# Feed-forward stage: the second norm inside the chunk loop, one chunk behind, with scale and shift of both norms on GpSimd

### What does this kernel compute?

```python
def _layernorm(x, g, b):
    mu = jnp.mean(x, axis=-1, keepdims=True)
    var = jnp.var(x, axis=-1, keepdims=True)
    return (x - mu) * jax.lax.rsqrt(var + EPS) * g + b
...
x = _layernorm(query + attn_out, ln1_g, ln1_b)
ffn = jax.nn.gelu(x @ W1 + b1, approximate=False) @ W2 + b2
return _layernorm(x + ffn, ln2_g, ln2_b)
...
x = x + _L0_xattn_ref(_layernorm(x, axis=-1), ...)
x = x + _L0_attn_ref(_layernorm(x, axis=-1), ...)
```

### What was edited?

The second loop is gone. Its work for chunk c-1 is done inside the first loop: after the statistics of a chunk VectorE works out its variances (4 tiles at a time), ScalarE takes the square root after it has copied the transposed next chunk, VectorE corrects the root and normalises in place in X1, GpSimd multiplies by ln2_g and adds ln2_b, and VectorE adds into X and takes statistics. The scale, shift and b2 of the first norm move from VectorE to GpSimd. VectorE's order in the loop is now: normalise of c+1 (first norm), second norm of c-1, add-up with statistics and variances of c, closing of c-1.

```diff
@@ -42,7 +42,7 @@
 SCALE = float(HD) ** -0.5
 EPS = 1e-5
 MASKED = -float(2 ** 100)
-NORMS = ("A", "F1", "F2", "M", "U", "B", "C", "V")
+NORMS = ("A", "F1", "M", "U", "B", "C", "V")
 TOP = 30.0
 
 
@@ -244,32 +244,40 @@
         def take_stats(big, t):
             return nc.vector.bn_stats(stats[:, bass.ds(t, 1), :].rearrange("p a s -> p (a s)"), tile_of(big, t))
 
+        def variance(dve, ts, ready):
+
+            st = lambda k: stats[:, ts, k]
+            n = lambda k: nt[:, k, ts]
+            dve.drain()
+            nc.vector.tensor_tensor(n(0), st(1), st(4), ALU.add)
+            nc.vector.tensor_tensor(n(1), st(1), st(4), ALU.subtract)
+            nc.vector.tensor_tensor(n(2), st(2), st(5), ALU.add)
+            dve.drain()
+            nc.vector.tensor_scalar(mean[:, ts], n(0), 0.5, None, ALU.mult)
+            nc.vector.scalar_tensor_tensor(n(3), n(1), 0.25, n(1), ALU.mult, ALU.mult)
+            nc.vector.tensor_scalar(n(4), n(2), 1.0 / D, EPS, ALU.mult, ALU.add)
+            dve.drain()
+            nc.vector.tensor_tensor(n(2), n(4), n(3), ALU.add)
+            dve.drain()
+            nc.vector.reciprocal(n(0), n(2)).then_inc(ready, 1)
+
+        def correct_root(dve, ts):
+
+            n = lambda k: nt[:, k, ts]
+            nc.vector.tensor_tensor(n(0), n(1), n(1), ALU.mult)
+            dve.drain()
+            nc.vector.tensor_tensor(n(0), n(0), n(2), ALU.mult)
+            dve.drain()
+            nc.vector.tensor_scalar(n(0), n(0), -0.5, 1.5, ALU.mult, ALU.add)
+            dve.drain()
+            nc.vector.tensor_tensor(rstd[:, ts], n(1), n(0), ALU.mult)
+            dve.drain()
+
         def moments_vector(dve, tag):
 
-            v_ready, r_ready, nth = s("var_ready"), s("root_ready"), NORMS.index(tag) + 1
-            st = lambda k: stats[:, :, k]
-            dve.drain()
-            nc.vector.tensor_tensor(nt[:, 0, :], st(1), st(4), ALU.add)
-            nc.vector.tensor_tensor(nt[:, 1, :], st(1), st(4), ALU.subtract)
-            nc.vector.tensor_tensor(nt[:, 2, :], st(2), st(5), ALU.add)
-            dve.drain()
-            nc.vector.tensor_scalar(mean[:], nt[:, 0, :], 0.5, None, ALU.mult)
-            nc.vector.scalar_tensor_tensor(nt[:, 3, :], nt[:, 1, :], 0.25, nt[:, 1, :], ALU.mult, ALU.mult)
-            nc.vector.tensor_scalar(nt[:, 4, :], nt[:, 2, :], 1.0 / D, EPS, ALU.mult, ALU.add)
-            dve.drain()
-            nc.vector.tensor_tensor(nt[:, 2, :], nt[:, 4, :], nt[:, 3, :], ALU.add)
-            dve.drain()
-            nc.vector.reciprocal(nt[:, 0, :], nt[:, 2, :]).then_inc(v_ready, 1)
-            dve.wait_ge(r_ready, nth)
-
-            nc.vector.tensor_tensor(nt[:, 0, :], nt[:, 1, :], nt[:, 1, :], ALU.mult)
-            dve.drain()
-            nc.vector.tensor_tensor(nt[:, 0, :], nt[:, 0, :], nt[:, 2, :], ALU.mult)
-            dve.drain()
-            nc.vector.tensor_scalar(nt[:, 0, :], nt[:, 0, :], -0.5, 1.5, ALU.mult, ALU.add)
-            dve.drain()
-            nc.vector.tensor_tensor(rstd[:], nt[:, 1, :], nt[:, 0, :], ALU.mult)
-            dve.drain()
+            variance(dve, slice(0, TILES), s("var_ready"))
+            dve.wait_ge(s("root_ready"), NORMS.index(tag) + 1)
+            correct_root(dve, slice(0, TILES))
 
         def moments_scalar(act, tag):
             act.wait_ge(s("var_ready"), NORMS.index(tag) + 1)
@@ -826,8 +834,8 @@
 
 
         def ffn():
-            Z = {n: s(f"F_{n}") for n in ("x_ready", "tr_done", "xT_ready", "up_done", "h_ready", "down_done",
-                                          "n_done", "g_done")}
+            Z = {n: s(f"F_{n}") for n in ("n1_ready", "x_ready", "x1_ready", "tr_done", "xT_ready", "up_done",
+                                          "h_ready", "down_done", "var_ready", "root_ready", "n2_ready", "y_ready")}
             UP = (1, 2)
             DN = (3, 4)
 
@@ -841,8 +849,22 @@
                 for c in (CHUNKS - 2, CHUNKS - 1):
                     chunk(c, c % 2)
 
+            def chunks_peeled(eng, chunk):
+
+                chunk(0, 0)
+                with eng.Fori(0, (CHUNKS - 2) // 2) as i:
+                    for q in (1, 0):
+                        chunk(2 * i + 2 - q, q)
+                chunk(CHUNKS - 1, (CHUNKS - 1) % 2)
+
+            def is_first(c):
+                return isinstance(c, int) and c == 0
+
             def is_last(c):
                 return isinstance(c, int) and c == CHUNKS - 1
+
+            def tiles(c):
+                return slice(TPC * c, TPC * (c + 1)) if isinstance(c, int) else bass.ds(TPC * c, TPC)
 
             def tensor(pe):
                 loaded_late(pe)
@@ -886,10 +908,17 @@
                                              ).then_inc(Z["h_ready"], 1)
                     if not is_last(c):
                         evacuate(c + 1)
+                    if not is_first(c):
+                        root(c - 1)
+
+                def root(c):
+                    act.wait_ge(Z["var_ready"], c + 1)
+                    nc.scalar.activation(nt[:, 1, tiles(c)], nt[:, 0, tiles(c)], ACT.Sqrt
+                                         ).then_inc(Z["root_ready"], 1)
 
                 evacuate(0)
-                chunks(act, chunk)
-                moments_scalar(act, "F2")
+                chunks_peeled(act, chunk)
+                root(CHUNKS - 1)
 
             def rows(name):
                 return rows_in[name][:].unsqueeze(1).to_broadcast([P, TPC, D])
@@ -899,66 +928,81 @@
                 moments_vector(dve, "F1")
 
                 def prepare(c, q):
-                    x = x1s[:, q, :, :]
+                    if not (isinstance(c, int) and c < 2):
+                        dve.wait_ge(Z["x1_ready"], c - 1)
+                        dve.wait_ge(Z["tr_done"], c - 1)
                     for k in range(TPC):
-                        normalised(X1, TPC * c + k, x1s[:, q, k, :])
-                    dve.drain()
-                    nc.vector.tensor_tensor(x, x, rows("ln1_g"), ALU.mult)
-                    dve.drain()
-                    nc.vector.tensor_tensor(x, x, rows("ln1_b"), ALU.add).then_inc(Z["x_ready"], 1)
-                    dve.drain()
-                    nc.vector.tensor_tensor(X1[:, bass.ds(TPC * c, TPC), :], x, rows("b2"), ALU.add)
-                    dve.drain()
+                        last = normalised(X1, TPC * c + k, x1s[:, q, k, :])
+                    last.then_inc(Z["n1_ready"], 1)
+
+                def add_up(c, q):
+                    zs = X1[:, tiles(c), :]
+                    dve.wait_ge(Z["x1_ready"], c + 1)
+                    dve.wait_ge(Z["down_done"], c + 1)
+                    nc.vector.tensor_tensor(zs, zs, PS[:, DN[q], :].rearrange("p (k d) -> p k d", d=D), ALU.add)
+                    dve.drain()
+                    for k in range(TPC):
+                        take_stats(X1, TPC * c + k)
+                    variance(dve, tiles(c), Z["var_ready"])
+
+                def second_norm(c):
+                    dve.wait_ge(Z["root_ready"], c + 1)
+                    correct_root(dve, tiles(c))
+                    for k in range(TPC):
+                        last = normalised(X1, TPC * c + k, tile_of(X1, TPC * c + k))
+                    last.then_inc(Z["n2_ready"], 1)
+
+                def close(c):
+                    dve.wait_ge(Z["y_ready"], c + 1)
+                    x = X[:, tiles(c), :]
+                    nc.vector.tensor_tensor(x, x, X1[:, tiles(c), :], ALU.add)
+                    dve.drain()
+                    for k in range(TPC):
+                        take_stats(X, TPC * c + k)
 
                 def chunk(c, q):
                     if not is_last(c):
                         prepare(c + 1, 1 - q)
-                    zs = X1[:, bass.ds(TPC * c, TPC), :]
-                    dve.wait_ge(Z["down_done"], c + 1)
-                    nc.vector.tensor_tensor(zs, zs, PS[:, DN[q], :].rearrange("p (k d) -> p k d", d=D), ALU.add)
-                    dve.drain()
-                    for k in range(TPC):
-                        take_stats(X1, TPC * c + k)
+                    if not is_first(c):
+                        second_norm(c - 1)
+                    add_up(c, q)
+                    if not is_first(c):
+                        close(c - 1)
 
                 prepare(0, 0)
-                chunks(dve, chunk)
-                moments_vector(dve, "F2")
-
-                def close(c, q):
-                    x = x1s[:, q, :, :]
-                    dve.wait_ge(Z["g_done"], c + 1)
-                    nc.vector.tensor_tensor(x, x, rows("ln2_b"), ALU.add)
-                    dve.drain()
-                    xr = X[:, bass.ds(TPC * c, TPC), :]
-                    nc.vector.tensor_tensor(xr, xr, x, ALU.add)
-                    dve.drain()
-                    for k in range(TPC):
-                        take_stats(X, TPC * c + k)
-
-                def open_(c, q):
-                    for k in range(TPC):
-                        last = normalised(X1, TPC * c + k, x1s[:, q, k, :])
```

(89 more changed lines are left out.)

### What did one profiled run look like?

One profiled execution on the slowest core, in us unless ns is written; L12 is line 12 of the kernel. 1 busy time (PEld: TensorE's weight loads), 2 busy tenths in 40 slices (PEclk: granted clock), 3 DMA queues, 4 the chain that ended last, 5 costly groups with the idle time before them and its releaser, 6 DMA issues.

```text
span 2277.4 us, 54867 instructions
## 1 busy us (share of the span) xinstructions
PE 1774.1 (78%) x20051; PEld 1085.0 (48%) x20084; DVE 1426.8 (63%) x2455; ACT 898.8 (39%) x1878; POOL 689.0 (30%) x468
## 2 busy tenths in 40 slices
PE   2999978158779778778665499939999989985496
PEld 1777755113323323323224277726676656664374
DVE  4766665747988898898963344555555556663233
ACT  2555544046456456456332133314343333331132
POOL 0111100215544544545435533311111022322232
PEclk9999989668778779879775599969999989995598
DMA  4000030000000000000001111130000300000113
GB/s 116 17 14 16 14 123 0 0 0 0 1 0 1 0 0 0 0 0 0 0 0 40 58 50 51 46 86 16 16 14 14 125 3 0 0 1 19 39 50 98
DMA packets 81411, 58.67 MB, mean 26 GB/s; under 512 B 12797, under 2 KB 74005, under 8 KB 81072
## 3 DMA queue, kind: packets, MB, share of 16 engines
q1 hardware_dynamic: 73632, 42.79, 6.6%
q0 software_dynamic: 6656, 12.70, 1.7%
q10 hardware_dynamic: 1040, 2.10, 0.3%
HBM read 41.70 MB, written 16.89 MB: 26 GB/s over the span
## 4 chain that ended last, share of the span: by engine, by line
PE 62%; DVE 14%; DVEq 10%; issue 6%; POOL 3%; ACT 3%; DMA 2%; SPq 0%; POOLq 0%; ACTq 0%
DVEq L1270 6%; PE PS L476 6%; PE PS L1455 5%; DVE hs L1274 5%; PE PS L1474 4%; PE PS L1071 4%; PE PS L513 3%; PE PS L481 3%; PE PS L520 2%; PE PS L1025 2%; PE PS L503 2%; DVE dBx L1265 2%; PE PS L1464 2%; POOL rows_by_expert L1706 2%; PE PS L434 2%
## 5 line engine op out<-in xcount | busy, mean ns | idle before, releaser
L1071 PE MATMUL PS<-hC,ident 128*128 128x512 f32 x512 | 327.9, 774 | 126.7 <-POOL hC L1308 102.9
L1308 POOL TENSOR_TENSOR hC<-hs,Cb 128x1024 f32<-128x1024 f32 x128 | 297.4, 2324 | 369.6 <-DVE hs L1274 338.8
L1274 DVE TENSOR_TENSOR_SCAN hs<-dA,dBx 128x1040 f32<-128x1040 f32 x128 | 369.5, 2887 | 44.9 <-ACT dA L1173 28.2
L813 POOL TENSOR_TENSOR qexp<-qT,mask 128x512 f32<-128x512 f32 (+1 forms) x96 | 127.5, 1328 | 733.5 <-DVE qT L618 459.0
L1071 PEld LDWEIGHTS PS<-hC,ident 128*128 128x128 f32 x512 | 112.3, 235 | 269.0 <-POOL hC L1308 146.1
L630 DVE TENSOR_REDUCE negm<-PS 128x8 bf16<-128x1024 f32 (+1 forms) x160 | 195.0, 1219 | 57.4 <-PE PS L434 52.4
L1173 ACT ACTIVATE dA<-delta,Aneg 128x512 f32<-128x512 f32 x256 | 170.0, 712 | 98.7 <-DVE hs L1274 67.3
L1265 DVE TENSOR_TENSOR dBx<-u,PS 128x1024 f32<-128x1024 f32 x128 | 154.0, 1203 | 32.6 <-PE PS L1083 29.7
L775 ACT ACTIVATE pT<-PS 128x512 f32<-128x512 f32 x192 | 107.4, 594 | 164.8 <-PE PS L481 102.9
L1659 DVE TENSOR_TENSOR zs<-PS,b1b 128x512 f32<-128x512 f32 x112 | 77.4, 691 | 123.0 <-PE PS L1455 115.8
L476 PE MATMUL PS<-qexp,kT 32*128 32x256 f32 x1024 | 144.9, 400 | 3.9 <-ACT pT L772 1.6
(11 more groups left out here) (272 smaller groups left out, 3388.6 us busy)
## 6 DMA issues: line engine op xcount, KB each, us to landing
ctxb<-in_ctx SPq DMA_DIRECT2D x64, 128.0 KB, 2.1
E_W<-in_ffn_W SPq DMA_DIRECT2D x32, 256.0 KB, 5.6
xin<-rows_by_expert SPq DMA_DIRECT2D x112, 65.0 KB, 1.8
b1b<-in_ffn_b SPq DMA_DIRECT2D x2, 2048.0 KB, 10.7
yb<-rows_by_token_U SPq DMA_DIRECT2D x16, 256.0 KB, 4.8
yb<-rows_by_token_V SPq DMA_DIRECT2D x8, 256.0 KB, 4.2
out<-X SPq DMA_DIRECT2D x8, 256.0 KB, 3.9
rows_by_expert<-XN,idx_g POOLq DMA_INDIRECT x96, 2.3
```

The costliest lines, as they stand in the source:

```text
L1071: last = nc.tensor.matmul(PS[:, B_Y[m], :], ident[:], hC[:, n % NX, m, :], start=n == 0, stop=n == DSTATE - 1)
L1274: nc.vector.tensor_tensor_scan(hs[:, n % NH, :, :, :].rearrange("p m b q -> p (m b q)"), dA[:, n % NA, :, :, :].rearrange("p m b q -> p (m ...
L1308: nc.gpsimd.tensor_tensor(hC[:, n % NX, :, :].rearrange("p m (b q) -> p m b q", q=SEQ), hs[:, n % NH, :, :, 1:], Cb[:, n % 2, :].rearrange ...
```

### How long did it take before?

| what | before |
|---|---|
| time, median of 3 runs | 2279.06 us (2277.82 to 2283.18) |
| the profiled execution: its own time / its span | 2279.26 us / 2277.4 us |
| feed-forward stage, first normalise to last statistics | 332.6 to 451.3 us |
| first loop, one chunk (start of L918 to the next) | 392.15 to 400.94 us |
| first loop, 332 to 405 us: busy | PE 62.24, DVE 37.05, ACT 30.26, POOL 0.00; granted clock 0.93 |
| second loop, 413 to 453 us: busy | PE 0.00, DVE 34.69, ACT 0.00, POOL 12.76 |
| L860 up-projection, 64 matmuls / 4 Gelus of one chunk | 647 ns / 687 ns each |
| L280 normalise x4 / L245 statistics x4 of one chunk | 1.11 us / 0.87 us |
| L1290, L1292, GpSimd 128x512, next stage | 1.04 us each |

### Faster or slower?

New time over old: 1.0043, so close to no change.

| | before | after |
|---|---|---|
| time, median | 2281.54 us (2277.82 to 2284.74, 5 runs) | 2290.94 us (2287.17 to 2293.20, 5 runs) |
| ratio to before | | 1.0043, 95% interval 1.0026 to 1.0059 |
| profiled execution: own time / span | 2279.26 / 2277.4 us | 2290.88 / 2289.0 us |
| feed-forward stage, first normalise to last statistics | 332.62 to 451.34: 118.7 us | 333.95 to 463.07: 129.1 us |
| first normalise to first add-up | 15.5 us | 16.1 us |

The kernel became 0.43% slower. The stage accounts for it: +0.6, +40.6 and -30.8 us give +10.4 us. (The stage begins 1.3 us later in the profile after; the traces of this study, alike ahead of the stage, have its start anywhere from 332.0 to 336.4 us, so stage lengths are the cleaner comparison.)

What follows compares the result with a forecast made beforehand. It took TensorE to pace the old first loop and a ring of about 15 us a chunk to bound the changed one; ring and tail less savings, about +7 us, plus clock, +6 us, gave 2292 us, range 2276 to 2307.

Steps and rivals of the forecast that it cites:

- The work removed: Second loop and gap between the loops: the change removes 37.5 us and 3.0 us, 40.5 us saved before the tail.
- tail: After the last chunk: variances, root, GpSimd twice and closing add about 10 us.
- What set the pace before: First loop before the change: TensorE sets the pace, 8.8 us a chunk; VectorE waits 3.54 us for each down-projection.
- The ring: Dependence chain through all engines, add-up to add-up: about 15 us; six chunks of eight grow about 6 us each, 37 us.
- the branch through ScalarE's root: From add-up over first normalise, GpSimd, transposes, copy, table load, root and second normalise: 13.3 us summed, about 15 with hand-offs.
- the down-projection's branch: The other way round the ring, over transposes and then 3.74 us of down-projection: about 14 us.
- The clock: TensorE idle some 5 us a chunk lowers its clock; slower down-projections counted at 1 us a chunk, +6 us.
- GpSimd's price: First norm's scale and shift on GpSimd: 2 x 1.1 us in the ring, plus allowance for hand-offs and overlap with VectorE.
- The case named for the other side: In the loop: short hand-offs, clock stays up, ring turns in 12.5 us, giving 2268 us; faster was given 0.12.

### Why was the prediction right in its result, and where its steps were off?

**Main cause.** The stage gives back all that it saves: within the loop most chunks take 15.0 to 16.6 us instead of 8.8, because VectorE's program order makes each chunk's transposes and down-projection wait for the add-up, variances and closing of earlier chunks. In the turn of 15.04 us, against one of 8.79 us before, variances and closing in front of the next first normalise make 3.67 us of the difference, the first norm's passes on GpSimd 1.22 us, and TensorE's transposes and down-projection, slower at the lower clock, 1.36 us. That this order, and not the amount of work, is the cost was shown by letting the first normalise run two chunks ahead with the same work: 2265.6 us, 25 us below the changed kernel and 0.7% below the one before. What tips the balance from even to 10 us slower is the first norm's scale and shift on GpSimd, two passes of 1.26 us in that ring for two of 0.69 us: with them put back on VectorE the kernel took 2281.2 us (1.0003 of before), and moved alone, without the second norm in the loop, it lengthened the stage by 10.8 us.

**The work removed.** The prediction took off 37.5 us of second loop and 3.0 us between the loops and added about 10 us of tail, 30.5 us in all. The time from the eighth add-up to the last statistics fell from 42.2 to 11.4 us, a saving of 30.8. This step was right.

**What set the pace before.** The prediction said that TensorE sets the pace of the first loop and that the change closes a ring. The first half is not so. TensorE idled 0.88 to 1.05 us in front of its transposes in six chunks, waiting for VectorE's shift, and the parts of the ring from one add-up to the next sum to the whole period of 8.79 us. The ring was closed before, and the change made it longer. With only the first norm's passes moved to GpSimd, VectorE, which still waited 7 us a chunk for the down-projection, had less to do, and yet the stage took 10.8 us more: the ring decides in the old kernel too.

**The ring.** It forecast periods of about 15 us by the branch through ScalarE's root, 14 by the down-projection, and so 37 us more over the loop. The loop grew by 40.6 us from first to eighth add-up. The chain through the root was summed well: VectorE was ready 14.9 to 15.5 us after the add-up before in five turns out of six. But it was not the branch that set the period: in these five turns VectorE then still waited 0.2 to 1.5 us for the down-projection. With ScalarE's root put ahead of its copy of the transposed chunk, which takes both table loads out of the ring, the kernel still took 2289.6 us. The step that failed is the weighing of the two branches, and it failed through the clock: the down-projection's branch was put at 14 us, with TensorE at full clock, and took 15.0 to 16.6.

**The clock.** The prediction counted 1 us a chunk, 6 us in all, for down-projections at the lower clock level. They took 5.36 us on average instead of 3.74, and the transposes 1.11 instead of 0.66: 1.6 and 0.4 us a chunk in the branch that now set the pace, but the other branch follows within 0.2 to 1.5 us, so less than that could be won. The prediction added its 1 us to the branch of 15 us, which hardly uses TensorE's clock; the clock acted on the branch of 14 us. That both ways give about 16 us is luck, and the sum came out close by it. Four filler matmuls a chunk in the idle stretch brought the down-projections to 4.82 us and the stage down by 2.8 us. How much a steady clock would give in full was not measured, since the filler left 2.4 to 3.8 us of idleness in five chunks of six; in the one full turn where it kept the down-projection at 3.74 us the period was 14.7 us, set by VectorE's branch.

**GpSimd's price.** The prediction allowed 1.1 us for each pass and added nearly 2 us for hand-offs and for GpSimd beside VectorE. The first norm's passes measured 1.26 us with 0.15 us between them, without the lengthening to 1.64 us that was feared, because VectorE idled meanwhile. That the move by itself costs the whole excess was not seen: the prediction had the two parts in one sum. The Trainium skill, GPSIMD Engine Reference, section 4.1 Engine selection, puts two-input elementwise operations at about twice VectorE's time; here it was 1.26 against 0.69 us, 1.8 times.

**Sum and counter-case.** The prediction's ring, less what was saved, came to +7 us and its clock to +6 us, 2292 us in all; measured were 10.4 us more in the stage and 2290.94 us. The case named for the other side, a ring of 12.5 us and 2268 us, did not arise in the change; periods of about 12 us and 2265.6 us came only when the first normalise ran two chunks ahead and so cut the ring.

### What carries over to other kernels?

Work folded into a loop is not paid by the engine's idle time, even when that is ample (VectorE waited 3.5 us per chunk before the change), but by where it stands in the program of the engine that feeds the others. Draw the chain from one add-up to the next through all engines and sum it; if it is longer than the busiest engine's work (even a wait of 0.9 us in front of that engine's work shows it), run the feeding step one chunk further ahead before moving anything else. And price a pass moved to a slower engine at its full length whenever its result is what the bottleneck waits for next.

### What did the runs show of the hardware?

- With VectorE and GpSimd active at once, VectorE operations on 4 values per partition with two inputs from SBUF lasted 1.22 and 1.01 us instead of 0.16 us, and ended together with the GpSimd pass running beside them (391.76 + 1.22 beside 391.69 + 1.27 us, and 393.38 + 1.01 beside 393.11 + 1.27 us). They stood until GpSimd was through. These are from the run with the first normalise two chunks ahead; with the root ahead of the copy the same two operations took 1.21 and 1.01 us. By the Trainium skill, SBUF — State Buffer, section "SBUF: two separate sides", a VectorE operation with two SBUF inputs and a GpSimd operation that reads SBUF exclude each other for the whole instruction of the one that started first; these lines agree. In the change itself this hardly showed (three such operations took 0.42 to 0.74 us), because there the ring left VectorE idle while GpSimd worked on the first norm.
- A table load and the root behind it took 1.28 + 0.20 us, with 0.02 us between them; the stage has fifteen such loads, for four in the stage before. With the loads taken out of the ring (the root ahead of the copy) the kernel did not get faster in a way that could be measured (1.0036 against 1.0043 of before, intervals overlapping).
- TensorE, idle for 5.9 to 6.3 us before the transposes in five chunks of the change, ran them at the 1.2 GHz level (1.11 us) each time and was back at 2.4 GHz in each up-projection behind them (3.79 us). Where it had been idle for 2.0 to 2.4 us (only the first norm's passes moved to GpSimd), all six transposes took 0.66 us, five of six down-projections 3.74 us and one 5.36. With filler matmuls transposes took 1.11 us behind 2.43 us of idleness and 0.66 us behind 3.75 us.
